# Two attentions and an MLP: three blocks with barriers made into one block

## The diff under test

The three phase functions no longer open a block and clear their semaphores. Each defines one function for each engine and returns them in an `EnginePrograms` object with its semaphores; `program` then opens one block in which each engine runs the three functions in turn, and clears the semaphores of all three once at its end. Bodies are moved as they are, except for the waits and the one moved DMA that follow: SyncE's MLP program begins after the last attention output matmuls (`first_o`) and loads the first piece of the next QKV weight after the last residual of the first attention (`first_res`) and behind the other loads; VectorE waits for `first_res` before the fourth ring slot of the MLP; SyncE's second attention waits for the last MLP matmuls and the last weight split; ScalarE waits for `wv_lo` before its first square.

```diff
+class EnginePrograms:
+    def __init__(self, sems, sync, scalar, gpsimd, vector, tensor):
+        self.sems, self.sync, self.scalar, self.gpsimd, self.vector, self.tensor = sems, sync, scalar, gpsimd, vector, tensor
...
 def attention0_phase(nc, a, g):
...
+        g.first_o, g.first_res = s["o"], s["res"]
...
-        with nc.Block() as block:
-            @block.sync
-            def _(sp):
+        def sync(sp):
...
-        m.clear()
+        return EnginePrograms(m.sems, sync, scalar, gpsimd, vector, tensor)
...
 def mlp0_phase(nc, a, g):
...
+        g.mlp_y, g.mlp_wsplit = s["y"], s["wsplit"]
...
+        def sync(sp):
+
+            sp.wait_ge(g.first_o, NT)
             sp.dma_start(b2[:, :], a["fc2_0_row"].to_broadcast([P, D])).then_inc(s["b2"], 16)
...
             load_gates(0)
-            load_w(0)
             sp.dma_start(att.wv, a["qkv1_w"][:, :, QK1:]).then_inc(ats["wv_in"], 16)
             for w, n in ((g.wgate, "gate_w"), (g.qn, "qn"), (g.kn, "kn")):
                 sp.dma_start(w, a[n]).then_inc(g.loaded1, 16)
+            sp.wait_ge(g.first_res, NT)
+            load_w(0)
...
+                    if isinstance(i, int) and i == 0 and n == RING - 1:
+                        dve.wait_ge(g.first_res, NT)
                     if has(0):
                         low(i, n)
...
-        m.clear()
+        return EnginePrograms(m.sems, sync, scalar, gpsimd, vector, tensor)
...
 def attention1_phase(nc, a, out, g):
...
+            sp.wait_ge(g.mlp_y, MC * NG)
+            sp.wait_ge(g.mlp_wsplit, 2 * NG)
             sp.dma_start(wout[:, :, :], a["out1_w"]).then_inc(s["wout"], 16)
...
                 if has(0):
+                    if not later(i):
+                        act.wait_ge(s["wv_lo"], 2)
                     for n in range(QG):
                         act.wait_ge(s["qk"], QG * i + n + 1)
...
-        m.clear()
+        return EnginePrograms(m.sems, sync, scalar, gpsimd, vector, tensor)
...
 def program(nc, a, out, phases=9):
...
-                if phases >= 1:
-                    attention0_phase(nc, a, g)
+                first = attention0_phase(nc, a, g)
...
-            if phases >= 2:
-                mlp0_phase(nc, a, g)
-            if phases >= 3:
-                attention1_phase(nc, a, out, g)
+            mlp = mlp0_phase(nc, a, g)
+            second = attention1_phase(nc, a, out, g)
+            with nc.Block() as block:
+                @block.sync
+                def _(sp):
+                    first.sync(sp)
+                    mlp.sync(sp)
+                    second.sync(sp)
...
+                @block.tensor
+                def _(pe):
+                    first.tensor(pe)
+                    mlp.tensor(pe)
+                    second.tensor(pe)
+            m0.sems = first.sems + mlp.sems + second.sems
+            m0.clear()
```

More of the change, by code:

```diff
@@ new lines, in step @@
+                if isinstance(i, int) and -1 <= i < 1:
+                    for n in range(4 * (i + 1), 4 * (i + 2)):
+                        part = slice(n * (NT // 8), (n + 1) * (NT // 8))
+                        nc.vector.scalar_tensor_tensor(
+                            g.hidden[:, part, :], mask_keys[:, part, :], -1.0,
+                            hide[:, part].unsqueeze(2).to_broadcast([P, NT // 8, S]), ALU.add, ALU.mult)\
+                            .then_inc(s["hidden"], 1)
+                if isinstance(i, int) and i == 3:
+                    dve.wait_ge(s["in_vb"], 32)
+                    for c in range(DC):
+                        last = nc.vector.tensor_copy(vbB[:, c, :], g.vb0[:, c:c + 1].to_broadcast([P, P]))
+                    last.then_inc(s["vb"], 1)
@@ new lines, in sums_of, with moments_of @@
+            def sums_of(n, first, end):
+                for k in range(first, end):
+                    nc.vector.bn_stats(mlp.st[:, k, :], g.X[:, GT * n + k, :]).then_inc(ms["stats"], 1)
+            def moments_of(n):
+                dve.wait_ge(ms["stats"], GT * (n + 1))
+                dve.sem_inc(s["dve_held"], 1)
+                for k in range(GT):
+                    nc.vector.bn_aggr(mlp.mv[:, k, :], mlp.st[:, k, :]).then_inc(ms["aggr"], 1)
+                dve.wait_ge(ms["aggr"], GT * (n + 1))
+                if n:
+                    dve.wait_ge(ms["rstd"], n)
+                nc.vector.tensor_scalar(mlp.veps[:, :], mlp.mv[:, :, 1], EPS0, None, ALU.add).then_inc(ms["eps"], 1)
@@ new lines, in vector, with tensor, tables, step @@
+            pipeline_by(VB, dve, step, NT, 5, 6)
+            dve.wait_ge(s["w1_lo"], 2)
+            dve.wait_ge(s["w2_lo"], 2)
+            dve.wait_ge(ms["h_lo"], 1)
+        def tensor(pe):
+            def tables(first, end):
+                for n in range(first, end):
+                    tab, k, c, _ = jobs[n]
+                    if n == FIRST:
+                        pe.wait_ge(s["table_out"], FIRST)
+                    for kc in range(DC):
+                        w = wada1[:, kc, c * P:(c + 1) * P] if k is None else \
+                            wada[:, kc, k * D + c * P:k * D + (c + 1) * P]
+                        last = nc.tensor.matmul(table_at[n], w, sT[:, kc, :],
+                                                start=(kc == 0), stop=(kc == DC - 1))
+                    last.then_inc(s["table_mm"], 1)
+            def step(i, has, turn):
+                pair = turn // 2 % 2
+                def turn_probs(n):
+                    for k in range(4):
+                        j = 4 * n + k
+                        last = nc.tensor.transpose(
+                            b_pt[:, k * P:(k + 1) * P],
+                            pr[:, turn % VB, 2 * j:2 * j + 2, :].rearrange("p h k -> p (h k)"), ident)
+                    last.then_inc(s["pT"], 1)
+                def product(to, off, done):
+                    for n in range(DC):
+                        cols = slice((off + n) * P, (off + n + 1) * P)
+                        for kc in range(DC):
+                            last = split_sum(nc.tensor, to[:, n * T2:(n + 1) * T2], wqkv_hi[:, kc, cols],
+                                             wqkv_lo[:, kc, cols], h_hi[:, pair, kc, :], h_lo[:, pair, kc, :],
+                                             n == 0 and kc == 0, kc == DC - 1)
+                    last.then_inc(s[done], 2)
+                if has(-4):
+                    pe.wait_ge(s["exped"], i - 3)
+                    if has(-5):
+                        pe.wait_ge(s["pT_out"], 2 * (i - 4))
+                    turn_probs(0)
+                if has(-6):
+                    pe.wait_ge(s["normed"], i - 5)
+                    if has(-7):
+                        pe.wait_ge(s["proj_out"], i - 6)
+                    elif isinstance(i, int) and i == 6:
+                        pe.wait_ge(s["pb"], 1)
+                        pe.wait_ge(s["own_lo"], 2)
+                    for c in range(DC):
+                        last = nc.tensor.transpose(b_pj[:, D + c * P:D + (c + 1) * P],
+                                                   o_sb[:, c * P:(c + 1) * P], ident)
+                    last.then_inc(s["oT"], 1)
+                if has(-5):
@@ L720, in step @@
[L720 to L727 removed]
+                    pe.wait_ge(s["pT_out"], 2 * (i - 4))
+                    if isinstance(i, int) and i == 5:
+                        pe.wait_ge(s["gate_out"], 1)
@@ new lines, in step @@
+                    for j in range(H // 2):
+                        for b in range(2):
+                            toks = slice(b * S, (b + 1) * S)
+                            last = nc.tensor.matmul(b_o[toks, 2 * j * HV:2 * (j + 1) * HV],
+                                                    PT[:, (turn - 5) % 2, j, toks],
+                                                    g.vm[:, (turn - 5) % VB, b, j, :], start=True, stop=True)
+                    last.then_inc(s["o"], 1)
+                if has(-4):
+                    pe.wait_ge(s["pT_out"], 2 * (i - 4) + 1)
+                    turn_probs(1)
@@ new lines, in step @@
+                if has(0) and turn % 2 == 0:
+                    pe.wait_ge(s["h_lo"], i + 2)
+                    if isinstance(i, int) and i == 0:
+                        pe.wait_ge(s["own_lo"], 1)
+                        pe.wait_ge(s["table_out"], FIRST)
+                    if has(-2):
+                        pe.wait_ge(s["k_out"], i)
+                    product(b_k, DC, "k")
+                if has(0) and turn % 2 == 1:
+                    if has(-2):
+                        pe.wait_ge(s["q_out"], i - 1)
+                    product(b_q, 0, "q")
@@ new lines, in step @@
+                if has(3):
+                    pe.wait_ge(s["xhat"], i + 4)
+                    if has(-1):
+                        pe.wait_ge(s["vm"], i)
+                    elif later(i + 3):
+                        pe.wait_ge(s["hT"], i + 3)
+                    for c in range(DC):
+                        last = nc.tensor.transpose(b_vx[:, D + c * P:D + (c + 1) * P],
```

(285 more changed lines are left out.)

1820 lines of the change are left out of this document (754 added, 1066 removed).

## What the kernel has to compute

```python
# layer 0
mod = silu(c) @ ada_w.T + ada_b
shift_msa, scale_msa, gate_msa, shift_mlp, scale_mlp, gate_mlp = jnp.split(mod, 6, axis=1)
h = _modulate(_layernorm(x), shift_msa, scale_msa)
x = x + gate_msa[:, None, :] * _attention(h, padding_mask, qkv_w, qkv_b, proj_w, proj_b)
h = _modulate(_layernorm(x), shift_mlp, scale_mlp)
h = gelu(h @ fc1_w.T + fc1_b) @ fc2_w.T + fc2_b
x = x + gate_mlp[:, None, :] * h
# layer 1
h = _ln(x, ln1_g, ln1_b) + shift
qkv = (h @ Wqkv.T).reshape(b, n, 3, H, HD)
q = _ln(q, qn_g, qn_b); k = _ln(k, kn_g, kn_b)
attn = softmax(einsum(q, k) / sqrt(HD))
x = x + einsum(attn, v) @ Wout.T
# then: top-k routing of the tokens to 8 experts, an MLP in each, added back
```

## Baseline

| | |
|---|---|
| time, median of 3 runs | 2490.36 us (2488.35 to 2491.99) |
| the profiled execution, its own time | 2488.94 us |
| its span in the profile | 2487.1 us |
| TensorE (PE) busy | 2349.6 us, 94% |
| VectorE (DVE) busy | 1906.3 us, 77% |
| ScalarE (ACT) busy | 1553.0 us, 62% |
| GpSimd (POOL) busy | 1039.4 us, 42% |
| mean granted TensorE clock | 0.964 |

### One profiled run, no edit

The page is one execution under the profiler, slowest core; times in us unless marked ns, Lnnn a source line. Parts: engine busy times, 40 slices in busy tenths (PEclk is TensorE's granted clock), DMA queues, the critical chain, the costliest instruction groups (busy, mean ns, idle before and its releaser), DMA issues. The chain is left out here.

```text
span 2487.1 us, 67188 instructions
## 1 busy us (share of the span) xinstructions
PE 2349.6 (94%) x24912; PEld 2078.2 (84%) x24912; DVE 1906.3 (77%) x3763; ACT 1553.0 (62%) x2982; POOL 1039.4 (42%) x939
## 2 busy tenths in 40 slices
PE   7999999899999899999999999999999727999997
PEld 6888888799999788888888888888888626999996
DVE  7999999666766688888888888888888586666663
ACT  6888888666666556556565565655556454556553
POOL 5888887300000134434344343443434203445543
PEclk8999999999999999999999999999999856999998
DMA  4111110110110100000000000000000022334423
GB/s 142 39 42 38 40 41 25 48 33 21 32 30 23 37 14 14 17 13 17 17 13 17 13 17 17 13 17 13 17 15 14 24 50 69 90 92 85 96 50 34
DMA packets 78720, 89.21 MB, mean 36 GB/s; under 512 B 18480, under 2 KB 72496, under 8 KB 76080
## 3 DMA queue, kind: packets, MB, share of 16 engines
q1 hardware_dynamic: 66352, 71.10, 9.3%
q0 software_dynamic: 12288, 17.05, 4.2%
HBM read 62.42 MB, written 25.69 MB: 35 GB/s over the span
## 5 line engine op out<-in xcount | busy, mean ns | idle before, releaser
L1273 POOL TENSOR_TENSOR a_rq<-a_vq,minus_half 128x8 f32<-128x8 f32 x256 | 417.8, 1641 | 99.2 <-DVE a_vq L1298 99.2
L1219 ACT ACTIVATE a_sq<-a_bqk 128x512 f32<-128x512 f32 x256 | 152.7, 597 | 356.7 <-PE a_bqk L126 356.7
L1268 POOL TENSOR_TENSOR a_rstd<-a_veps,minus_half 128x1 f32<-128x1 f32 x63 | 34.8, 553 | 581.0 <-DVE a_veps L1345 581.0
L124 PE MATMUL a_bqk<-wqk_hi,a_h_lo 128*128 128x512 f32 x512 | 208.7, 408 | 7.9 <-PEq L158 4.4
L126 PE MATMUL a_bqk<-wqk_hi,a_h_hi 128*128 128x512 f32 x512 | 201.9, 394 | 0.0
L125 PE MATMUL a_bqk<-wqk_lo,a_h_hi 128*128 128x512 f32 x512 | 201.8, 394 | 0.0
L1290 DVE TENSOR_TENSOR a_qk<-a_bqk,a_rq 128x512 f32<-128x512 f32 x256 | 176.0, 688 | 28.6 <-POOL a_rq L1273 28.6
L2041 DVE TENSOR_TENSOR e_u_lo<-e_u,e_u_hi 128x512 fp32r<-128x512 f32 x128 | 89.1, 696 | 126.9 <-ACT e_u_hi L1904 123.7
L1899 ACT ACTIVATE e_u<-e_bu,e_b 128x512 f32<-128x512 f32 x128 | 88.3, 690 | 156.9 <-PE e_bu L126 143.9
L1206 ACT COPY a_vs<-a_ba 64x512 f32<-64x512 f32 x256 | 148.8, 581 | 53.6 <-PE a_ba L126 48.9
L1282 DVE TENSOR_REDUCE a_ss<-a_sq 128x8 f32<-128x512 f32 x256 | 173.8, 679 | 5.7 <-ACT a_sq L1219 4.4
(11 more groups left out here) (329 smaller groups left out, 8057.1 us busy)
## 6 DMA issues: line engine op xcount, KB each, us to landing
a_qk<-gates_of_rows SPq DMA_DIRECT2D x32, 256.0 KB, 4.3
tokens<-a_xs SPq DMA_DIRECT2D x64, 128.0 KB, 1.8
out<-a_xs SPq DMA_DIRECT2D x64, 128.0 KB, 1.7
e_w<-in_fc1s SPq DMA_DIRECT2D x8, 1024.0 KB, 4.8
e_w<-in_fc2s SPq DMA_DIRECT2D x8, 1024.0 KB, 4.8
a_gate<-gates_of_rows SPq DMA_DIRECT2D x122, 64.0 KB, 2.5
X<-in_x SPq DMA_DIRECT2D x56, 128.0 KB, 2.1
wst<-in_qkv_w SPq DMA_DIRECT2D x16, 128.0 KB, 2.5
```

What stands on the lines that cost most here:

```text
L124: tensor.matmul(to, w_lo, x_hi, start=start, stop=False)
L1219: nc.scalar.activation(sq[:, n * BK:(n + 1) * BK], b_qk[:, n * BK:(n + 1) * BK], ACT.Square).then_inc(s["sq"], 1)
L1273: nc.gpsimd.tensor_tensor(rq[:, 8 * n:8 * n + 8], vq[:, 8 * n:8 * n + 8], g.mhalf[:, 0:8], ALU.pow).then_inc(s["rq"], 1)
```

## On the chip

The kernel needs nearly the same time, 0.36% less.

The changed kernel takes 2480.13 us (median of 5 runs, 2479.3 to 2483.42), the kernel before 2490.36 us (median of 5 runs, 2487.97 to 2491.99). The ratio is 0.9964, with a 95% interval of 0.9953 to 0.9974: faster by about 9 us, 0.36%.

A forecast was written before the change was run, and what follows sets the result against it. The prediction took the hand-over between stages, not an engine's throughput, as the bound where the change acts. Pause 4.4, chain-limited start 3.8 and clock 1 gave 9.2 us off 2490.4, so 2481.5 us, between 2475 and 2488.

The forecast's parts named there:

- The full pause at the first boundary: Between first attention and MLP: TensorE starts 4.4 us earlier and the whole 4.4 us counts, as the MLP keeps it busy.
- the barrier's pause: First boundary: TensorE idles 4.42 us, waiting for GpSimd's last residual tile until 468.06, then 1.6 us more for the barrier.
- The clock: Behind the first boundary: if the shorter pause keeps the granted clock up, up to 2 us return; only 1 counted.
- the drain of the pipelines: Ahead of the first boundary: the drain stays, so only 1 us of up to 2 us was counted for the clock.
- a chain through ScalarE, VectorE and GpSimd: Start of the second attention: matmuls start 4.4 us earlier, but the chain's powers can end only some 3.8 us earlier.
- Clearing all semaphores once, at the third boundary: Third boundary, which then clears all semaphores at once: a cost put at under 1 us.
- the sum: Gain at the first two boundaries: 4.4 + 3.8 + 1 = 9.2 us of 2490.4.
- The opposite case: Drained stretches or joined loops: lower clock for longer or rougher loops, ending at 2493 us; chances 0.19 within 0.2%, 0.04 slower.

## Afterwards

### Why the prediction was right

The prediction was 9.2 us less (2481.5 us); the change brought 9 us (ratio 0.9964, 0.9953 to 0.9974; 2480.13 us). Main cause: two barriers had stopped TensorE for 4.4 us each, at the head of the MLP and at the head of the second attention, and the first pause also halved its clock for the matmuls behind it. With only the first barrier put back the kernel took 2485.35 us where the changed one took 2480.05 us, and TensorE's pause of 4.4 us and 6.4 us between the last projection and the last MLP matmul came back. Point by point:

- **The full pause at the first boundary was claimed.** Shown. The MLP's first matmul had begun 4.7 us after the last projection matmul's start; now it begins 0.1 us after it. The claim rested on TensorE being busy throughout in the MLP, so that a start 4.6 us earlier ends at least 4.6 us earlier; the last MLP matmul came 6.2 us earlier, the rest being the clock.
- **It was said that the barrier's pause is a wait for GpSimd's last residual tile plus the barrier's own work.** Shown: with all joined, and TensorE made to wait for that tile alone, the first MLP matmul came 3.3 us after the last projection matmul's start, against 4.7 us with the barrier and 0.1 us with neither. The wait for the slowest engine was 3.2 us of it, the barrier and the clearing 1.4 us (read in the trace before alone it is 1.6 us, from the end of GpSimd's tile at 468.06 to 469.67). At the end of the MLP 0.9 us of the 1.4 us was left, since the earlier start ran more matmuls at the half clock, and in the total time none that could be measured (2485.39 and 2485.35 us), as the kernel with the wait alone lost 0.6 us elsewhere, behind the second attention.
- **The clock was counted with 1 us, and 2 us as the most.** This term was too small. The MLP's matmuls take 376.8 us from first to last where they begin at a granted clock of 0.50, and 375.2 and 375.1 us where they begin at 1.00, so 1.6 to 1.7 us came back; after the 3.2 us wait without a barrier it cost 2.1 to 2.2 us. The prediction held the drain of the pipelines ahead of the boundary against the clock. The drain does lower it, around a wait of 2.25 us for ScalarE, to 0.50 between 456.20 and 459.40 in the changed kernel; but there it is back at 1.00 ahead of the boundary and, without the pause, stays so behind it. The Trainium skill (TensorE: Matmul & The Clock Gate, Part 1) gives 426.7 ns from start to start of 512-column matmuls at 1.2 GHz and 215.7 ns at 2.4 GHz; at half clock the timeline before has them 0.43 us apart (470.23, 470.65 and 471.08), which agrees, and at full clock the timeline after has them 0.23 us apart (842.91, 843.60 and 844.30 for every third of them), which is a little slower than the page, and the measurement decides.
- **At the second boundary 3.8 us of a pause of 4.4 us were claimed, by a chain through ScalarE, VectorE and GpSimd.** Right in kind. The four powers ended 16.3 us after the start of the last MLP matmul and now end 12.5 us after it, 3.9 us earlier; the first probability-times-value matmul gains 3.4 to 3.5 us, 0.3 to 0.4 us less than claimed. With this barrier alone put back, that distance grew by 3.4 us and the kernel took 2481.78 us. How much of it arrives in the total depends on what stands beside it: 1.7 us between the medians of that kernel and the changed one, as by their traces the changed one is 1.3 us slower behind the second attention, and 3.3 us between the kernel before and the one that has only the first barrier (2488.65 and 2485.35 us), as the one with the first barrier is only 0.3 us slower there.
- **Clearing all semaphores once, at the third boundary, was put at under 1 us.** Right as a bound, but it stood outside the sum and was not nothing. VectorE's idle time there was 4.27 us before, and 4.60, 4.59 and 4.60 us in the three profiles of kernels that clear all three stages' semaphores at once (the changed kernel twice, and the one in which TensorE waits for GpSimd's tile). A further 0.6 us is lost in those three from the routing's first matmul to the last of the experts' first layer (473.7 against 473.1 us), so 0.9 us in all. The number of semaphores does not explain it alone: with the second barrier back, where the same ones are cleared as in the kernel before, the idle time was 3.88 us. The cause of the 0.9 us stays open.
- **The opposite case, more half clock in the drained stretches or loops that run less smoothly, did not come in the second attention.** Behind the second boundary the half clock before came in two spells, from about 849 to 856 us and from 866 to 876 us, and now in one, from about 855 to 869 us. The long loop of the second attention takes 1091.7 us in one profile of the changed kernel and 1090.3 us in the other, 1090.4 us before. In the slower one the difference builds up evenly over the loop; why single executions differ by 1.4 us there is not known. The 0.6 us behind the third boundary may be of this kind, but what causes them was not tested.

The mechanism was right at both boundaries, and the closeness of the sum is in part luck, as its errors leaned in opposite ways: 6.2 us instead of 5.4 at the first boundary, 3.5 us instead of 3.8 at the second, and 0.9 us given back at and behind the third, which the sum left out, with 8.1 and 8.9 us left at the end of the two profiles.

### What to carry to other kernels

A barrier between stages costs the bounding engine its wait for the slowest engine, the barrier's own work, and whatever its clock loses through the pause. Here that was 3.2, 1.4 and 1.6 us at one boundary, so joining the engine programs was worth more there (6.2 us) than the 4.4 us of idle time that the profile shows. Taking away only the barrier's own part while the bounding engine still waited for the slowest one brought nothing in the total (2485.39 against 2485.35 us). Price such a pause by what stands behind it: before a stage in which the engine is always busy it counts in full, before a chain of other engines only as far as that chain can start earlier. The waits that replace the barrier (first writes behind the last readers of their place) cost nothing where, as here, those readers are done by the time that the writes come (VectorE's write to the fourth ring slot of the MLP comes at 477.34 us, the residual that it waits for is done at 470.80 us). And measure the whole program as well as the place: 0.9 of the 9.7 us gained at the two boundaries were lost again behind a third one.

### What the runs showed of the hardware

- The granted clock follows TensorE's own work and pauses, not the barrier: behind a wait of 3.05 us for another engine's tile it was 0.50, and at the same place without the wait 1.00. A pause at a boundary is not needed for it to fall: in the changed kernel it is also 0.50 between 456.20 and 459.40, around a wait of 2.25 us in the thin end of the first attention, and from about 855.6 to 869 us, after TensorE had been busy for only 3.18 of 5.40 us (850.0 to 855.4) in the thin start of the second.
- A pause that is made shorter but not removed gives back less than its length: with TensorE's first MLP matmul 1.4 us earlier and the clock still at 0.50 behind it, the last one came 0.9 us earlier.
- The half clock in the first 40 us lasts a different time from execution to execution of one kernel (granted clock 0.57 and 0.95 in the window from 26 to 34 us), which shifts all that follows by 2.4 us; over all profiles here the last projection matmul starts between 463.3 and 467.5 us. The Trainium skill (TensorE: Matmul & The Clock Gate, Part 1) says that the number of slow matmuls at the start of one kernel varies from run to run; these two profiles agree. Two traces are therefore compared by distances from a landmark behind the start, and not by absolute times.
